# Reordering the handover from attention to the expert tiles, with the gates on ScalarE and an earlier row table

**Trace summary.** How to read it: one execution, slowest core, us unless ns; L and a number is a source line. 1 busy time by engine, 2 the same in 40 slices (tenths; PEclk the granted TensorE clock), 3 DMA queues, 4 the chain that set the end, 5 groups by cost and what they waited for, 6 DMA issues and landing times.

```text
span 133.7 us, 3689 instructions
## 1 busy us (share of the span) xinstructions
PE 123.1 (92%) x1059; PEld 87.2 (65%) x1059; DVE 99.6 (75%) x287; ACT 91.2 (68%) x388; POOL 90.3 (68%) x163
## 2 busy tenths in 40 slices
PE   5969999899999999999999968898799999999980
PEld 5948554455665666576657846786568887887970
DVE  4955587988799998897999669566956574889542
ACT  0140889999689899989799653376648786776510
POOL 6989799999976569975791466667552664765000
PEclk9999999999999999999999999689999999999997
DMA  2658999889999900011112231111253331151152
GB/s 55 168 172 237 273 197 309 235 311 299 299 304 301 299 7 0 5 40 40 44 44 59 51 80 60 40 34 50 77 160 91 103 104 43 40 163 40 48 157 78
DMA packets 14269, 17.09 MB, mean 128 GB/s; under 512 B 2084, under 2 KB 12968, under 8 KB 14153
## 3 DMA queue, kind: packets, MB, share of 16 engines
q1 hardware_dynamic: 11321, 14.06, 35.3%
q0 software_dynamic: 1504, 2.24, 6.8%
q10 hardware_dynamic: 1424, 0.56, 1.5%
HBM read 13.31 MB, written 9.85 MB: 173 GB/s over the span
## 4 chain that ended last, share of the span: by engine, by line
PE 65%; DMA 10%; issue 7%; SPq 4%; DVE 4%; ACT 4%; POOL 4%; POOLq 0%; DVEq 0%; ACTq 0%
PE ps_s L1471 12%; PE ps_t L1487 11%; PE ps_m L1505 7%; PE ps_t L1659 4%; PE ps_s L1467 4%; POOL y_lines L712 4%; DMA x_nat<-in_x_dram 3%; PE ps_s L1634 3%; SPq L490 3%; PE ps_s L1638 2%; DMA y_lines<-w_nat,x_tiles 2%; PE ps_s L1635 2%; ACT probs L833 2%; DMA w_nat<-y_lines 2%; PE ps_s L1604 2%
## 5 line engine op out<-in xcount | busy, mean ns | idle before, releaser
L833 ACT ACTIVATE probs<-ps_s,neg_max 128x128 f32<-128x128 f32 x128 | 45.9, 428 | 3.1 <-DVE neg_max L965 2.9
L833 ACT ACTIVATION_READ_ACCUMULATOR probs<-ps_s,neg_max 128x1 f32 x128 | 33.5, 268 | 0.0
L712 POOL DMA_INDIRECT y_lines<-w_nat,x_tiles x21 | 20.7, 983 | 13.6 <-issue 8.1
L965 DVE TENSOR_REDUCE neg_max<-ps_s 128x4 f32<-128x512 f32 x32 | 20.8, 684 | 5.1 <-PE ps_s L1471 4.8
L705 POOL DMA_INDIRECT sorted_du<-pay,place_i x16 | 15.8, 986 | 6.9 <-issue 3.5
L1471 PE MATMUL ps_s<-k_slot,qT 32*128 32x512 f32 x64 | 18.0, 640 | 0.0
L1659 PEld LDWEIGHTS ps_t<-w_sb,hiddenT 128*128 128x128 f32 x100 | 14.1, 196 | 6.0 <-issue 4.0
L1487 PE MATMUL ps_t<-ident,probs 128*128 128x128 f32 x128 | 17.9, 279 | 0.0
L1659 PE MATMUL ps_t<-w_sb,hiddenT 128*128 (+1 forms) x100 | 17.2, 295 | 0.4 <-issue 0.4
L1197 DVE SCALAR_TENSOR_TENSOR cond_w_sb<-cond_w_sb,ps_s 128x256 f32<-128x256 f32 x25 | 10.4, 416 | 8.1 <-ACT cond_w_sb L873 8.1
L973 DVE COPY probsT<-ps_t 128x512 f32<-128x512 f32 x25 | 15.9, 666 | 0.4 <-PE ps_t L1487 0.2
(11 more groups left out here) (289 smaller groups left out, 256.5 us busy)
## 6 DMA issues: line engine op xcount, KB each, us to landing
sorted_du<-blank_rows SPq DMA_DIRECT2D x1, 5850.0 KB, 22.1
w_nat<-in_L_ffn_W_dram SPq DMA_DIRECT2D x2, 1024.0 KB, 8.8
x_tiles<-sorted_du SPq DMA_DIRECT2D x25, 65.0 KB, 1.8
w_nat<-y_lines SPq DMA_DIRECT2D x4, 256.0 KB, 2.8
x_nat<-in_x_dram SPq DMA_DIRECT2D x2, 256.0 KB, 3.8
y_lines<-x_tiles SPq DMA_DIRECT2D x1, 512.0 KB, 6.7
cond_w_sb<-in_L_cond_W_dram SPq DMA_DIRECT2D x6, 64.0 KB, 2.8
out_dram<-x_nat SPq DMA_DIRECT2D x3, 128.0 KB, 1.8
```

The costliest lines, as they stand in the source:

```text
L712: pool.indirect_dma_start(out=y_lines, out_offset=bass.IndirectOffsetOnAxis(ap=x_tile(t)[:, D:D + 1].bitcast(I32), axis=0), in_=y_tile(t), ...
L833: last = nc.scalar.activation(probs[:, n % 3, i, :], ps_s[z][:, T * i:T * i + T], ACT.Exp, bias=neg_max[:, z, i:i + 1], accum_out=row_sum[ ...
L965: nc.vector.tensor_reduce(neg_max[:, n % 2, QC * i:QC * i + QC], s_bank(n, i).rearrange("i (c j) -> i c j", c=QC), AX, ALU.max, negate=True)\
```

**Timings so far.**

- three runs: 134.2, 134.25 and 136.52 us, median 134.25
- profiled execution: 135.42 us, span 133.7 us, mean granted clock 0.982
- busy, share of the span: TensorE 92%, VectorE 75%, ScalarE 68%, GpSimd 68%
- 72 to 88 us, busy: TensorE 14.00 of 16.00 us, granted clock 0.89
- 98 to 128 us, busy: TensorE 29.55 of 30.00 us, granted clock 1.00
- chain that ended last: TensorE 65%, DMA 10%, issue 7%

**Task.**

```python
x = x + attention(condition(x, category, W, b), ...)   # 8 batches of 128 tokens, 128 channels, 16 heads
du = diffusion_reaction(x, zX, zY, zR)                 # [8, 128, 128]

logits = einsum('bsd,de->bse', du, Wg)                 # 8 experts
top_vals, top_idx = top_k(logits, 2)
probs = softmax(top_vals)
weights = einsum('bsk,bske->bse', probs, one_hot(top_idx, E))
out = 0
for e in range(8):
    h = silu(du @ W1[e]) * (du @ W2[e])                # 256 hidden units
    out = out + (h @ W3[e]) * weights[..., e][..., None]
x = x + out
```

**Change tried.** Five things are changed. The gates of units 2 to 4 are computed on ScalarE instead of GpSimd. The chosen experts are compared as integers, without the cast to floats. The row table of tiles 8 to 15 is written after the places of unit 2 instead of beside tile 3. The expert numbers of tiles 0 and 1 are read among the last attention steps. And the lists of TensorE, ScalarE and VectorE are reordered between unit 2 and tile 2: VectorE has the silu and gate of tile 0 ahead of the ranks of batch 6, and TensorE turns tile 0's gated states ahead of batch 6's positions, and has batch 7's positions behind the first `expert_down`.

```diff
@@ GpSimd
-            carry_gates(2)
-            send_tokens(2)
-            carry_gates(3)
-            send_tokens(3)
-            carry_gates(4)
-            send_tokens(4)
+            for u in range(2, 5):
+                send_tokens(u)
@@ ScalarE
+            def carry_gates(u):
+
+                act.wait_ge(gap_tanh, u + 1)
+                act.wait_ge(c_quarter, 1)
+                for k, sign in enumerate((0.25, -0.25)):
+                    last = nc.scalar.activation(pay[:, batches(u), k, D + 1:D + 2],
+                                                gap_t[:, slots_of(u)].rearrange("t (b a) -> t b a", a=1),
+                                                ACT.Identity, bias=quarter[:, 0:1], scale=sign)
+                last.then_inc(pay_gate, 1)
...
             copy_probsT_half(STEPS - 1, 0)
+            copy_probsT_half(STEPS - 1, 1)
             spread_inverses(B - 1)
             first_residual(3)
-            copy_probsT_half(STEPS - 1, 1)
             copy_invT(4)
             tanh_gap(2)
+            carry_gates(2)
             repeat_du(2)
+            round_x(0)
+            round_x(1)
             first_residual(4)
             last_reaction()
-            round_x(0)
-            round_x(1)
             copy_duT(3)
+            tanh_tile(0)
             repeat_du(3)
-            tanh_tile(0)
+            tanh_gap(3)
             copy_duT(4)
-            tanh_gap(3)
-            round_x(2)
             for t in range(1, TILES + 2):
                 if t == 2:
                     tanh_gap(4)
+                    carry_gates(4)
...
+                if t == 1:
+                    round_x(2)
+                    carry_gates(3)
                 if t - 1 < TILES:
                     copy_turned(t - 1)
@@ VectorE, rank_experts
-                nc.vector.tensor_copy(top_f[:, here, :], top_i[:, here, 0:2]).then_inc(index_f, 1)
-                dve.wait_ge(index_f, u + 1)
-                nc.vector.tensor_tensor(chosen_b[...], expert_f[...], top_f[...], ALU.is_equal)
+                nc.vector.tensor_tensor(chosen_b[...], expert_i[...], top_i[...].bitcast(I32), ALU.is_equal)
@@ VectorE
             rank_experts(2)
             find_places(2)
+            tabulate_second()
             norm_y(4)
             diffuse_along(3)
             diffuse(3)
+            rest_of_x(0)
+            rest_of_x(1)
             last_terms()
-            rest_of_x(0)
             diffuse_along(4)
             diffuse(4)
-            rest_of_x(1)
-            rank_experts(3)
             silu(0)
             gate_hidden(0)
+            rank_experts(3)
             find_places(3)
+            rest_of_x(2)
             rank_experts(4)
-            rest_of_x(2)
             for t in range(1, TILES):
...
-                if t == 3:
-                    tabulate_second()
@@ TensorE
             weigh_values(STEPS - 2)
+            experts[0] = load_expert(0)
             transpose_inverses(4)
             positions(2)
+            weigh_values(STEPS - 1)
+            experts[1] = load_expert(1)
             laplace_tokens(3)
-            weigh_values(STEPS - 1)
             turn_x(0)
             turn_x(1)
             start_residual(4)
             end_residual(4)
-            experts[0] = load_expert(0)
-            experts[1] = load_expert(1)
             transpose_du(3)
+            expert_up(0, experts[0])
             laplace_tokens(4)
-            expert_up(0, experts[0])
             score_experts(3)
-            transpose_du(4)
...
                 if t == 1:
+                    transpose_du(4)
+                    turn_x(2)
                     score_experts(4)
-                    positions(3)
+                if t == 2:
+                    positions(4)
                 if t - 1 < TILES:
                     turn_hidden(t - 1)
+                if t == 1:
+                    positions(3)
                 if t - 3 >= TILES - BACK:
                     bring_back(t - 3 - TILES + BACK)
-                if t == 1:
-                    turn_x(2)
-                    positions(4)
```

More of the change, by code:

```diff
@@ L120, in adaln_attention_reaction_moe @@
         expert_i = sb("expert_i", [T, 4, E], I32)
-        expert_f = sb("expert_f", [T, 4, E])
         before_b = sb("before_b", [T, T], BF16)
@@ L184, in adaln_attention_reaction_moe @@
         top_i = sb("top_i", [T, 2, 8], U32)
-        top_f = sb("top_f", [T, 2, 2])
         gap = sb("gap", [T, 2])
         gap_t = sb("gap_t", [T, 2])
+        quarter = sb("quarter", [T, 1])
         chosen_b = sb("chosen_b", [T, PAIRS, 4, E], BF16)
@@ L273, in adaln_attention_reaction_moe @@
         zero_out = sem("zero_out")
+        c_quarter = sem("c_quarter")
         c_token = sem("c_token")
@@ L339, in adaln_attention_reaction_moe @@
         index_done = sem("index_done")
-        index_f = sem("index_f")
         chosen_done = sem("chosen_done")
@@ L626, in number_tokens @@
             def number_tokens():
+                pool.memset(quarter[:, :], 0.25).then_inc(c_quarter, 1)
                 pool.iota(token_i[:, :], pattern=[[TOPK, HALF * T]], base=TOPK * HALF * T, channel_multiplier=0)\
@@ L1070, in rank_experts @@
                 dve.wait_ge(index_done, u + 1)
-                nc.vector.tensor_copy(top_f[:, here, :], top_i[:, here, 0:2]).then_inc(index_f, 1)
-                dve.wait_ge(index_f, u + 1)
-                nc.vector.tensor_tensor(chosen_b[:, pair_of(u), blocks(u), :], expert_f[:, 0:TOPK * n, :],
-                                        top_f[:, here, :].rearrange("t b (k a) -> t (b k) a", a=1)
-                                        .to_broadcast([T, TOPK * n, E]), ALU.is_equal).then_inc(chosen_done, 1)
+                nc.vector.tensor_tensor(chosen_b[:, pair_of(u), blocks(u), :].rearrange("t (b k) e -> t b k e", k=TOPK),
+                                        expert_i[:, 0:TOPK * n, :].rearrange("t (b k) e -> t b k e", k=TOPK),
+                                        top_i[:, here, 0:2].bitcast(I32).rearrange("t b (k a) -> t b k a", a=1)
+                                        .to_broadcast([T, n, TOPK, E]), ALU.is_equal).then_inc(chosen_done, 1)
             def find_places(u):
@@ L1270, in _ @@
             nc.vector.tensor_copy(part_f[:, :], part_i[:, :]).then_inc(cast_done, 1)
-            nc.vector.tensor_copy(expert_f[:, :, :], expert_i[:, :, :]).then_inc(cast_done, 1)
-            dve.wait_ge(cast_done, 3)
+            dve.wait_ge(cast_done, 2)
             nc.vector.tensor_scalar(onehot[:, :], cat_f[:, :], part_f[:, 0:1], None, ALU.is_equal)\
```

**Forecast.** Engines wait for each other in order of issue at the handover (75 to 97 us), then TensorE is the limit. Gains of 0.5 + 0.7 = 1.2 us, plus 0.4 us of clock, made 132.6 us, between 131.3 and 134.4.

**After the run.** New time over old: 1.0124, so slower.

The changed kernel takes 136.96 us in the median of 20 runs (134.92 to 138.22), the kernel before 135.66 us in 20 runs beside it. The ratio is 1.0124, with a 95% interval of 1.0073 to 1.0174: slower by 1.2%, where 132.6 us had been forecast. The profiled execution took 137.87 us, with a span of 136.1 us and a mean granted clock of 0.958 (before: 133.7 us and 0.982). It is one of the longest of the 20: eleven of them had a mean clock of 0.975 and took 136.49 to 137.26 us.

A forecast was written before the change was run, and what follows sets the result against it.

The forecast's parts named there:

- The clock: Granted clock, low from 83.6 to 90.2 us: with fewer TensorE waits perhaps half the loss returns, counted as 0.4 us.
- The expert-number loads: Before batch 6's transposes: moving the two loads into the last attention steps leaves some 0.5 us of TensorE's 1.01 us idle.
- Batch 7's positions behind tile 2's products: At the handover: tile 2 goes first, but its low parts and tile 1's gate come behind other work; given nothing net.
- way to the other side: VectorE's ranks and places end about 1 us later, tile 1's gate waits, the low clock stays longer: 135.2 us.
- The row table of the second half: Start of second half: table written some 15 us earlier, loads issued at about 92 us, TensorE's 0.71 us wait goes.
- The sends: Less gate work on GpSimd and one cast fewer per ranking on VectorE shorten them; no longer last to end; no size.

**Why the prediction was wrong.**

**The main cause.** Tile 1's gate stands on VectorE's list behind batch 7's places, and the new order makes these places late. With this one gate moved ahead of them and nothing else changed, the kernel took 135.9 us instead of 137.34 us on the same chip, where the kernel before took 135.45 us. The loss has two parts, the wait itself and a longer stretch at the low clock.

The wait: with dummy transposes in TensorE's waits (of the identity, into columns that nobody uses), which held the clock at 1.00, the changed kernel took 134.7 us and the kernel before, filled likewise, 133.69 us. That is 1.0 us, or 0.8 us if the difference of the two chips is taken off. With dummies and the gate moved it was 133.43 us.

The clock: in the profiled execution of the changed kernel TensorE ran at the low clock (0.50, 1.2 GHz) from about 83.9 to 94.1 us, in that of the kernel before from 84.4 to 87.8 us. The dummies alone took the changed kernel from 137.34 to 134.7 us: 2.6 us of its time were the low clock. The kernel before pays 1.6 to 1.9 us for it in about two runs of three and next to nothing in the others.

How the loss divides depends on the set of runs. On the chip where it took 137.34 us the changed kernel was 1.9 us slower, 0.6 us by the order and 1.3 us by the clock. In the 20 runs of each kernel the medians are 1.3 us apart, and there the three changed runs at a mean clock of 0.999 or more (134.92 to 135.25 us) were already 1.1 us above the lower level of the kernel before (133.69 to 134.25 us, six runs): nearly all of it was the order.

**The start of the sum.** The forecast took its gains off 134.25 us, the median of three runs of the kernel before, but read them from an execution of 135.42 us at a mean clock of 0.982. In 20 runs the median of before is 135.66 us, with a lower level of 133.69 to 134.25 us, which on the two chips where the clock is on record goes with 0.991 or more. So 134.25 us had hardly a low clock in it, and the 0.4 us that the forecast took off for the clock could not come out of it. Of the 4.4 us between 132.6 and 136.96 us, 1.4 us are this start, 1.6 us the gain that did not come and 1.3 us the loss that did. That the change stayed within 2% of the kernel before, for which the forecast gave 0.74, says nothing for its mechanism: the sign was wrong.

**What bounds the kernel.** The prediction said that the engines wait for each other in order of issue at the handover, and that what TensorE gains or loses there reaches the end. This held: tile 8's products came 2.5 us later (100.13 against 97.63 us) and the span was 2.4 us longer. The forecast looked in the right place and had the balance there wrong.

**The expert-number loads.** Said to bring 0.5 us. Counted from the transposes of du for batches 4 and 5, which stand ahead of the change in both kernels (72.55 us before, 72.11 us after), batch 6's transposes came after 6.77 us before and 5.86 us after: 0.9 us. The TensorE idle of 1.01 us went altogether. The term was too small as far as two traces show; the loads were not moved alone, and other work was reordered in the same stretch.

**Batch 7's positions behind tile 2's products.** Given nothing net. This is the step that failed. The forecast saw that tile 2's third product would wait for its low parts and that tile 1's gate stands behind batch 7's places, set both against tile 2's earlier start, and called it even without adding up the chain. The gain came: tile 2's products started 1.94 us earlier. But the positions are also what batch 7's places wait for, and VectorE works strictly down its list. Its list kept batch 7's places between tile 1's silu and tile 1's gate. So a chain arose: tile 2's products, the first down product, the positions, the places, the gate, the turn of tile 1. VectorE was idle for 2.01 us in it and TensorE for 1.11 us, and from the start of tile 2's products to the start of tile 3's it took 6.40 us instead of 3.23 us. Moving the gate alone ahead of the places gave back 1.4 us (135.9 against 137.34 us on the same chip). Even with it moved, and the clock at 1.00, tile 3's products start 0.6 us later than before (86.89 against 86.27 us): the positions and the wait for tile 2's low parts (0.43 us in the changed kernel) now stand between tile 2 and tile 3. The forecast named the wait for tile 1's gate as its way to the other side, at 135.2 us, and put nothing of it in the sum; its chance of 0.04 was for slower by over 2%, which 135.2 us is not, so that way had no chance of its own. It laid the fault on tile 0's silu and gate ahead of batch 6's ranks. Those were not the main loss, for with tile 1's gate moved and batch 6's ranks left behind them the kernel was 0.26 us faster than before at full clock. They were not shown to be free: with batch 7's positions put back ahead of tile 2, TensorE waited 1.37 us for them instead of 0.85 us.

**The row table of the second half.** Said to bring 0.7 us, the whole of TensorE's wait for data. The loads were issued at 91.67 us as foreseen (about 92 us), and that wait went. From tile 7's products to tile 9's, however, it took 4.52 us instead of 4.89 us: 0.37 us. At full clock, with dummies in both, tile 3's to tile 8's products took 9.14 us instead of 9.59 us: 0.45 us. The rest of the wait had run beside another one, for ScalarE's copy of tile 6's hidden states: before, TensorE went idle at 96.21 us and that copy ended at 96.68 us, 0.24 us ahead of the turn that waited for the data; now 0.49 us of a wait for it show ahead of the down product. So the idle time before this instruction gave little more than half of itself; the next wait in the same place took the rest. The sends, which the forecast had shorter and no longer last, ended at 90.20 us instead of 89.58 us, behind the late places of batch 7, and SyncE waited for them before it issued the loads.

**The clock.** Said to return 0.4 us of its loss. It took more than before instead: 1.3 us more between the medians on the chip of the experiments, 0.2 us in the 20 runs. The prediction took the loss as going with the number of waits before 84 us; but TensorE was busier than before in the 6 us ahead of the fall (4.59 against 4.11 us), and the clock fell all the same, and then stayed low for 10.2 us instead of 3.4 us. In most of the 20 runs the mean clock was 0.975 and not the 0.958 of the profiled one, so the stretch was shorter there. While it is low, every matmul in the chain above is longer too: the four matmuls of the first down product took 1.22 us against 0.71 us in the same place with dummies. The Trainium skill, page "TensorE: Matmul & The Clock Gate", section "What's actually happening", puts it so: "the default state is throttled, and activity releases the throttle." The traces agree: dummies that compute nothing of use, in the places of the waits, were enough to hold the clock at 1.00 in the profiled executions of both kernels, and at 0.993 or more in 29 of the 30 runs with dummies.

**Left open.** Why the clock fell in some executions of one kernel and not in others, with the same instructions in the same order, was not tried. Nor was the row table on its own, nor the gates on ScalarE or the integer comparison; the 0.37 and 0.45 us are each read from two traces. One of ten runs with dummies and the gate first took 135.96 us at a mean clock of 0.969, so dummies in two of the waits did not always hold the clock. Across the two chips differences below about 0.3 us are not to be trusted, since the lower level of before differs by 0.2 us.

**What to carry to other kernels.**

When a piece of work is moved later on one engine, look up who waits for its result, and what stands behind that waiter on its own list: the cost appears there, here one gate that had no need of the places in front of it. Take a wait's removal at its full length only if the same instruction has no second wait of nearly that length under it. And where TensorE has several short waits close together, price the clock as a term of its own, with the trace of a kernel filled with dummies as the reference: it was 2.6 us of the changed kernel's median here, and a few transposes of the identity in the gaps bought it back. Start a forecast from the same execution that its rows are read from, or from runs at the same mean clock.

**What the runs showed of the hardware.**

The kernel before has two levels of time 1.6 to 1.9 us apart, and they go with a stretch at the low clock that is there or not: 19 dummy transposes, which lengthen the list of work, made it faster in the median by 1.9 us (133.69 against 135.58 us on the same chip) and brought all ten runs within 0.36 us of each other. The changed kernel spread over 3.3 us in 20 runs, from 134.92 us at a mean clock of 1.000 to 137.87 us at 0.958 (and 138.22 us in the one that does not fit), and with 16 dummies over 0.17 us in ten. A fall of the clock did not need a long idle stretch: the longest single wait of TensorE in the 6 us ahead of it was 0.98 us.
